# A first layer norm in four parts with its projections behind each part, an early load of q, Gram matrices summed ahead of the logits, and edge weights behind them

### What does this kernel compute?

```python
def _top_p_attention(X, W1, W2, W3):
    q = X @ W1.T @ W2.T
    k = X @ W3.T
    logits = q @ k.T / TAU
    probs = softmax(logits)
    ...                                     # keep the largest probs until they sum to 0.9, per row
    return A / jnp.maximum(A.sum(-1, keepdims=True), 1e-12)

def _L0_gnn_ref(X, S, W1, W2, W3, U1, U2, ln_g, ln_b):
    R = S + eye; R = R / R.sum(-1, keepdims=True)
    Z, Xf, Xa = 0, X, X
    for n in range(2):
        A = _top_p_attention(Xa, W1, W2, W3)
        Xf = R @ Xf
        Xa = A @ Xa
        Z = Z + Xf @ U1[n].T + Xa @ U2[n].T
    return layernorm(X + Z) * ln_g + ln_b

h = relu(layernorm(x));  x = x + _L0_gnn_ref(h, adj, ...)
h = relu(layernorm(x));  x = x + _L1_gnn_ref(h, adj, W, a)   # graph attention over the edges of adj
```

### Which lines change?

x is loaded in four parts of 8 tiles, each normed by itself; the reciprocal root is made by GpSimd in place of ScalarE's Sqrt and VectorE's reciprocal. PE waits for the part that a chunk needs. ScalarE starts seven small loads of constants, and SyncE's queue, in place of ScalarE's, stores the q chunks; it loads the first two pairs of q as soon as the first chunk is stored. The Gram matrix of step 0 is summed in four blocks behind each chunk's projection; that of step 1 in tiles 0 to 7, 8 to 11 and 12 to 19 between the norm, the projection and the q product of step 0's last pair, the rest behind the first logits of step 1. Both use another PSUM bank. The first q of step 1 is loaded within step 0. The two products of the edge weights stand behind the logits of the second tile, and `exps` of the first tile ahead of the second `form_out`.

```diff
+
+        def wide_bank(c):
+            return ps_lg[:, c % 3 // 2, 512 * (c % 3 % 2):512 * (c % 3 % 2) + 512]
+
+        def gram_bank(n):
+            return ps_a[:, 0:D] if n else ps_lg[:, 1, 512:512 + D]
...
         @block.sync
         def _(sp):
-            sp.dma_start(ev[:, 0], x_v).then_inc(s_x, 16)
-            consts = [(w2_sb[0:DA, 0:DA], w2t), (w2_sb[0:DA, DA:2 * DA], w2t),
-                      (w2_sb[DA:2 * DA, 0:DA], w2t), (w2_sb[DA:2 * DA, DA:2 * DA], w2t),
-                      (w13_sb[:, 0:DA], w3t), (w13_sb[:, DA:2 * DA], w1t), (w13_sb[:, 2 * DA:3 * DA], w3t),
-                      (u1_sb[:], u1t.rearrange("s d o -> d s o")), (u2_sb[:], u2t.rearrange("s d o -> d s o")),
-                      (gw_sb[:, 0:D], gat_w), (ga_sb[:], gat_a)]
-            for dst, src in consts:
+            for c in range(4):
+                sp.dma_start(ev[:, 0, 8 * c:8 * c + 8], x_v[:, 8 * c:8 * c + 8]).then_inc(s_x[c], 16)
+            for dst, src in ((u1_sb[:], u1t.rearrange("s d o -> d s o")), (u2_sb[:], u2t.rearrange("s d o -> d s o")),
+                             (gw_sb[:, 0:D], gat_w), (ga_sb[:], gat_a)):
...
                 sp.wait_ge(tp_full, ring["form", NP * n + g - 2, 0] + 1)
                 load_q(n, g)
 
+            def store_q_wide(c):
+                sp.wait_ge(i_last_out, c + 1)
+                sp.dma_start(q_dram[0, 2 * c:2 * c + 2].rearrange("g k i -> k g i"),
+                             q_wide[c % 2][0:DA].rearrange("k (g i) -> k g i", i=256)).then_inc(s_qi[c % 2], 16)
+
+            store_q_wide(0)
+            store_q_wide(1)
+            sp.wait_ge(s_qi[0], 16)
+            for g in range(2):
+                load_q(0, g)
+            for c in range(2, NT // 4):
+                store_q_wide(c)
+            for u in range(2):
+                load_adj(0, u)
             for k in range(2):
                 sp.wait_ge(s_qi[k], 16 * (NT // 8))
-            for g in range(2):
-                load_q(0, g)
-            for u in range(2):
...
                         for j in range(2):
                             sp.dma_start(xf_nat[:, j:NT - 2:2, 0:D],
                                          z_dram[1, 0:NP - 1, :, j, :].rearrange("g p d -> p g d")).then_inc(xf_load, 16)
+                        sp.wait_ge(lg_full, 2 * NT)
+                        sp.wait_ge(tp_full, ring["form", NP - 1, 0] + 1)
+                        sp.wait_ge(q_store, 16 * (NP - 1))
+                        for k in range(2):
+                            load_q(1, k)
                 if n == 0:
                     sp.wait_ge(q_store, 16 * NP)
-                    for g in range(2):
-                        load_q(1, g)
                     load_zx(0)
...
                             pl.memset(coef[:, n, power, 4 * k + of_l:4 * k + of_l + 1], sign * c)
             pl.tensor_copy(form[0:DA, DA:2 * DA], ident[0:DA, 0:DA]).then_inc(s_coef, 1)
             pl.drain()
+
+            roots, newton = cum[:, 0, 0:NT], cum[:, 1, 0:NT]
+            for c in range(4):
+                part = slice(8 * c, 8 * c + 8)
+                pool.wait_ge(s_var, c + 1)
+                pl.tensor_tensor(roots[:, part], st_a[:, part], half_minus[:, 0:1].to_broadcast([P, 8]), ALU.pow)
+                pl.drain()
+                pl.tensor_tensor(newton[:, part], roots[:, part], roots[:, part], ALU.mult)
+                pl.drain()
+                pl.tensor_tensor(newton[:, part], newton[:, part], st_a[:, part], ALU.mult)
+                pl.drain()
+                pl.tensor_scalar(newton[:, part], newton[:, part], -0.5, 1.5, ALU.mult, ALU.add)
+                pl.drain()
+                pl.tensor_tensor(st_b[:, part], roots[:, part], newton[:, part], ALU.mult).then_inc(s_root, 1)
 
...
         @block.scalar
         def _(act):
             sc = nc.scalar
-            act.wait_ge(s_var, 1)
-            sc.activation(st_b, st_a, ACT.Sqrt).then_inc(s_std, 1)
+            for dst, src in ((w13_sb[:, 0:DA], w3t), (w13_sb[:, DA:2 * DA], w1t), (w13_sb[:, 2 * DA:3 * DA], w3t),
+                             (w2_sb[0:DA, 0:DA], w2t), (w2_sb[0:DA, DA:2 * DA], w2t),
+                             (w2_sb[DA:2 * DA, 0:DA], w2t), (w2_sb[DA:2 * DA, DA:2 * DA], w2t)):
+                act.dma_start(dst, src).then_inc(s_const, 16)
...
                 if c >= 2:
                     act.wait_ge(s_qi[c % 2], 16 * (c // 2))
                 sc.copy(q_wide[c % 2][0:DA], accum[c % 2][0:DA, :]).then_inc(i_last_out, 1)
-                act.wait_ge(i_last_out, c + 1)
-                act.dma_start(q_dram[0, 2 * c:2 * c + 2].rearrange("g k i -> k g i"),
-                              q_wide[c % 2][0:DA].rearrange("k (g i) -> k g i", i=256)).then_inc(s_qi[c % 2], 16)
 
             h_out(0)
             for c in range(NG):
                 if c + 1 < NG:
                     h_out(c + 1)
-                rows, off = rows_of(2 * c), rows_off(2 * c)
-                bank = ps_lg[:, c // 2 % 2, 512 * (c % 2):512 * (c % 2) + 512]
+                rows, off, bank = rows_of(2 * c), rows_off(2 * c), wide_bank(c)
                 act.wait_ge(i_prod, c + 1)
                 sc.activation(k_t[rows, 512 * (c % 4):512 * (c % 4) + 512], bank[rows], ACT.Copy,
                               accum_out=k_part[rows, 0, c % 4:c % 4 + 1]).then_inc(i_prod_out, 1)
...
             def gram_out(n):
                 m = 5 * n
                 act.wait_ge(m_full, m + 1)
-                sc.copy(xn_t[:, 0:D], ps_r[:, 0:D]).then_inc(m_out, 1)
+                sc.copy(xn_t[:, 0:D], gram_bank(n)).then_inc(m_out, 1)
                 act.wait_ge(m_full, m + 2)
                 sc.copy(xn_t[:, D:D + DA], ps_r[:, D:D + DA]).then_inc(m_out, 1)
                 act.wait_ge(m_full, m + 3)
                 act.wait_ge(s_coef, 2)
                 sc.activation(form[0:DA, 0:DA], ps_r[0:DA, D + DA:D + 2 * DA], ACT.Copy, scale=1.0 / N
                               ).then_inc(m_out, 1)
-                if n == 0:
-                    act.wait_ge(m_full, 4)
-                    sc.copy(xn_t[:, 256:256 + D], ps_r[:, 256:256 + D]).then_inc(m_out, 1)
-                    act.wait_ge(m_full, 5)
-                    sc.copy(gw_sb[:, D:D + 2], ps_r[:, 384:386]).then_inc(m_out, 1)
+
+            def ends_weights_out():
+                act.wait_ge(m_full, 4)
+                sc.copy(xn_t[:, 256:256 + D], ps_r[:, 256:256 + D]).then_inc(m_out, 1)
+                act.wait_ge(m_full, 5)
+                sc.copy(gw_sb[:, D:D + 2], ps_r[:, 384:386]).then_inc(m_out, 1)
 
...
             for n in range(STEPS):
                 gram_out(n)
                 form_out(NP * n)
+                exps(tile_no(n, 0, 0))
                 form_out(NP * n + 1)
-                exps(tile_no(n, 0, 0))
+                if n == 0:
+                    ends_weights_out()
                 for s in range(16):
                     work(n, -1, s)
...
-            def inverse(k):
-                dve.wait_ge(s_std, k)
-                v.reciprocal(st_c, st_b)
-                v.drain()
-
-            def rectified(dst, src):
-                return v.scalar_tensor_tensor(dst, src, 0.0, bc(st_c), ALU.max, ALU.mult)
+                return col.unsqueeze(2).to_broadcast([P, 8, D])
+
+            def center(c):
+                part = slice(8 * c, 8 * c + 8)
+                dve.wait_ge(s_x[c], 16)
+                v.tensor_reduce(st_a[:, part], ev[:, 0, part], AX.X, ALU.add)
+                v.drain()
+                v.tensor_scalar(st_c[:, part], st_a[:, part], 1.0 / D, None, ALU.mult)
+                v.drain()
+                v.tensor_tensor(ev[:, 0, part], ev[:, 0, part], bc(st_c[:, part]), ALU.subtract)
+                v.drain()
+                v.tensor_tensor(ev[:, 1, part], ev[:, 0, part], ev[:, 0, part], ALU.mult)
+                v.drain()
+                v.tensor_reduce(st_c[:, part], ev[:, 1, part], AX.X, ALU.add)
+                v.drain()
+                v.tensor_scalar(st_a[:, part], st_c[:, part], 1.0 / D, LN_EPS, ALU.mult, ALU.add).then_inc(s_var, 1)
+
+            def rectified(c):
+                part = slice(8 * c, 8 * c + 8)
+                dve.wait_ge(s_root, c + 1)
+                v.scalar_tensor_tensor(h_nat[:, part, 0:D], ev[:, 0, part], 0.0, bc(st_b[:, part]), ALU.max, ALU.mult
+                                       ).then_inc(s_h, 1)
...
-            dve.wait_ge(s_x, 16)
-            center(ev[:, 0], ev[:, 0])
-            inverse(1)
-            rectified(h_nat[:, :, 0:D], ev[:, 0]).then_inc(s_h, 1)
+            center(0)
+            for c in range(4):
+                if c < 3:
+                    center(c + 1)
+                rectified(c)
 
...
             def under(T):
                 j, k = T % 2, T % 4
                 dve.wait_ge(hi_ready, T + 1)
+                if T == 0:
+                    for stored in s_qi:
+                        dve.wait_ge(stored, 16 * (NT // 8))
                 v.scalar_tensor_tensor(w_buf[:, 0:N], exps_of(T), hi[:, k:k + 1], exps_of(T), ALU.is_le, ALU.mult,
```

(89 more changed lines are left out.)

### What does the profiler show before the change?

How to read it: one execution, slowest core, us unless ns; L and a number is a source line. 1 busy time by engine, 2 the same in 40 slices (tenths; PEclk the granted TensorE clock), 3 DMA queues, 4 the chain that set the end, 5 groups by cost and what they waited for, 6 DMA issues and landing times.

```text
span 2561.2 us, 44067 instructions
## 1 busy us (share of the span) xinstructions
PE 2036.5 (80%) x15407; PEld 1782.0 (70%) x15407; DVE 2010.9 (79%) x3784; ACT 1852.7 (72%) x2917; POOL 763.8 (30%) x1525
## 2 busy tenths in 40 slices
PE   3659999999998996188877787788488792899998
PEld 1338788788877894067767676677377791888888
DVE  3499888888888831678788878888988824999996
ACT  3588788877888733999988789789399621666665
POOL 0135232433234201333433542544244301111110
PEclk9679999999999997589989899899799895999999
DMA  2102222222222332012332234233233336455451
GB/s 57 40 20 91 91 90 95 93 91 90 90 95 75 99 116 80 2 53 69 65 78 74 73 79 79 73 77 77 38 77 75 96 95 201 173 192 193 175 195 59
DMA packets 73983, 235.88 MB, mean 92 GB/s; under 512 B 11376, under 2 KB 52208, under 8 KB 53232
## 3 DMA queue, kind: packets, MB, share of 16 engines
q1 hardware_dynamic: 72560, 231.61, 30.3%
q10 hardware_dynamic: 1152, 1.05, 0.2%
HBM read 220.30 MB, written 12.34 MB: 91 GB/s over the span
## 4 chain that ended last, share of the span: by engine, by line
PE 43%; ACT 20%; DVE 13%; issue 10%; DMA 5%; DVEq 4%; ACTq 4%; SPq 0%; POOL 0%; POOLq 0%
PE ps_lg L1461 5%; PE ps_tp L1507 5%; PE ps_a L1532 5%; ACT unread L752 4%; PE ps_a L1517 4%; PE ps_r L1658 4%; PE ps_r L1517 4%; PE ps_r L1532 4%; PE ps_a L1658 4%; ACT e_ring L719 4%; DMA adj_ring<-in_adjt 3%; PE ps_lg L1647 3%; DVE cand L1137 2%; ACT at_ring L824 2%; DVE e_ring L1055 2%
## 5 line engine op out<-in xcount | busy, mean ns | idle before, releaser
L824 ACT COPY at_ring<-ps_tp 128x512 f32<-128x512 f32 x512 | 288.2, 578 | 285.1 <-PE ps_tp L1507 280.6
L1461 PE MATMUL ps_lg<-k_t,q_cur 64*128 64x512 f32 x1024 | 291.4, 692 | 188.2 <-DVE e_ring L1055 174.9
L752 ACT ACTIVATE unread<-e_ring,minus,rate 128x4096 uint8<-128x4096 f32 x108 | 410.6, 3802 | 5.0 <-issue 0.6
L1507 PE MATMUL ps_tp<-ident,e_ring 128*128 128x128 f32 x1728 | 279.3, 287 | 115.4 <-ACT at_ring L824 115.4
L1055 DVE TENSOR_SCALAR_CACHE_REDUCE e_ring<-ps_lg 128x2048 f32<-128x2048 f32 x108 | 247.5, 2291 | 154.1 <-PE ps_lg L1461 148.9
L1137 DVE MAX8 cand<-w_buf 128x8 f32<-128x256 f32 x1024 | 340.1, 410 | 0.1
L1507 PEld LDWEIGHTS ps_tp<-ident,e_ring 128*128 128x128 f32 x1728 | 206.5, 147 | 184.2 <-ACT at_ring L824 138.5
L541 POOL TENSOR_SCALAR tgt<-zrow 128x1 f32<-128x1 f32 x64 | 126.3, 1974 | 608.9 <-ACT e_ring L719 486.0
L1461 PEld LDWEIGHTS ps_lg<-k_t,q_cur 64*128 64x128 f32 x1024 | 98.3, 206 | 293.5 <-DVE e_ring L1055 178.9
L1130 DVE SCALAR_TENSOR_TENSOR w_buf<-e_ring,hi 128x4096 f32<-128x4096 f32 x54 | 242.1, 4483 | 72.2 <-ACT hi L815 63.9
L1256 DVE SCALAR_TENSOR_TENSOR e_ring<-e_ring,vst 128x4096 f32<-128x4096 f32 x49 | 217.9, 4482 | 22.4 <-issue 22.4
(11 more groups left out here) (360 smaller groups left out, 4816.9 us busy)
## 6 DMA issues: line engine op xcount, KB each, us to landing
adj_ring<-in_adjt SPq DMA_DIRECT2D x128, 1024.0 KB, 5.1
e_ring<-in_adj SPq DMA_DIRECT2D x16, 2048.0 KB, 7.6
adj_ring<-in_adj SPq DMA_DIRECT2D x16, 2048.0 KB, 7.6
q_cur<-q_scratch SPq DMA_DIRECT2D x64, 64.0 KB, 2.3
z_scratch<-z_out SPq DMA_DIRECT2D x16, 128.0 KB, 1.7
k_t<-z_scratch SPq DMA_DIRECT2D x16, 128.0 KB, 2.1
k_t<-in_x SPq DMA_DIRECT2D x16, 128.0 KB, 2.2
x_scratch<-k_t SPq DMA_DIRECT2D x16, 128.0 KB, 5.3
```

The source lines that it names most:

```text
L752: sc.activation(unread[:], exps_of(T), (ACT.Relu, ACT.Sign)[kind], bias=minus1[:], scale=rate[:, k:k + 1], accum_out=sums[:, k, kind:kind ...
L824: sc.copy(at_ring[:, i % 4, :], ps_tp[:, use % 2, :]).then_inc(tp_out, 1)
L1461: mm = t_.matmul(ps_lg[:, u, 512 * c:512 * c + 512], q_cur[rows, g % 2, P * j:P * j + P], k_t[rows, col:col + 512], start=True, stop=True)
L1507: mm = t_.transpose(bank[:, P * i:P * i + P], exps_of(T)[:, P * blk:P * blk + P], ident[:])
```

### How long did it take before?

| what | value |
|---|---|
| time, median of 3 runs (lowest, highest) | 2568.04 us (2562.99, 2568.91) |
| the profiled execution: its time, its span | 2563.01 us, 2561.2 us |
| mean granted TensorE clock of the profiled execution | 0.913 |
| busy share of the span: PE, DVE, ACT, POOL | 80%, 79%, 72%, 30% |
| chain that ended last: PE, ACT, DVE, issue, DMA | 43%, 20%, 13%, 10%, 5% |
| start: logits of one half tile copied out by DVE (L1055) | 2.29 us |
| start: ScalarE's copies per 512-row chunk (L659, L677, L681, L665) | 0.59, 0.59, 0.58, 0.58 us |
| start: the chain's pieces "ACTq L667" between chunks, one per chunk | 0.58 us |
| start: DVE's whole-width operations on 4096 elements per partition (five) | 4.42 to 4.44 us each |
| chain, first transposes (L1425) start; last copy of q (L665) starts | 34.94 us; 61.09 us |
| PE granted clock, 45 to 60 us; 60 to 75 us; 970 to 980 us; 980 to 989 us | 1.00; 0.66; 0.83; 0.52 |
| POOL, small operations of one kind on 128x2 (L597), mean of 32 | 714 ns |

### What happened to the run time?

Run time went down by 0.61%.

The kernel after the change took 2553.18 us (median of 6 runs, 2547.10 to 2554.75) beside 2567.09 us for the kernel before (6 runs, 2562.99 to 2571.28): ratio 0.9939, 95% interval 0.9927 to 0.9950, faster by 14 us. The forecast was 2513 us, with a range of 2500 to 2530. Single moments are compared in the traces, where such a difference between sets stays in.

What follows compares the result with a forecast made beforehand. The prediction took the start and the turn to step 1 as stretches where nothing overlaps, bounded by a serial chain of waits. Gains of 42 + 14 - 1 = 55 us gave 2513 us, range 2500 to 2530.

Steps and rivals of the forecast that it cites:

- the start: Up to the first exponentials: nothing overlaps, so loading x in four parts brings the exponentials from 91.5 to near 49, 42 us earlier.
- the turn from step 0 to step 1: Step 0's last matmul to step 1's exponentials, 36.4 us: q's trip goes and the Gram matrix shrinks, together about 14 us less.
- Behind both stretches the pipeline is unchanged, and nothing there waited for the old start: After the start and after the turn: all that follows shifts by what is taken out, keeping the 55 us.
- The last part of h: Norm in the start: VectorE's wide operations keep their 22 us in quarters, the last part being ready near 31 us.
- the last two need about 2.5 us each of ScalarE copies: Projections in the start: six chunks hidden behind the norm, the last two about 2.5 us each plus a fill.
- The sum: Whole kernel: 42 us from the start plus 14 from the turn, less 1 for the edge weights, is 55 us.
- the forecast 40: Start: the first logits begin near 40 us instead of 67.1, q being loaded already.
- the first half tile of logits: Start, from logits to exponentials: two half tiles of logits at 2 us and two copies at 2.3 us.
- The edge weights: Start: the edge weights come back on ScalarE later, costing about 1 us.
- The trip of q through DRAM, 6 us, goes: Turn to step 1: the wait for q's way through DRAM, 6 us, disappears.
- The Gram term: Turn: of the 8.1 us Gram matrix, 20 of 32 tiles fill PE's waits, costing about 2 us; the other 12 take 3.
- The rival: TensorE's clock: granted mean falls from 0.913 by 0.06, PE's 43% grows over 70 us, 2585 us; chance of slower 0.02.

### Why the change gained 14 us and not 55

The main cause. The moments below are those of VectorE's first compare with the threshold in a pair of tiles; pairs 0 to 15 are step 0, 16 to 31 step 1. By the traces the change had gained 31.4 us at the first pair of step 1 and only 10.9 us at its last. The larger part of that loss comes from the norm's new reciprocal root: it rounds h differently, and three more pairs of tiles go a longer way through VectorE, which costs 15 to 24 us. Of the 45 us that the traces miss of the forecast, another 15 were missing in the start and 6 in the turn from step 0 to step 1. The prediction ended its sum with "Behind both stretches the pipeline is unchanged, and nothing there waited for the old start". This step failed: it gave the new root's effect on the values no term. The pipeline's program is unchanged, but which way it takes depends on the data. A pair of tiles in which some row has two equal values at the border of its kept set takes VectorE through a replace (4.4 us) and a compare (4.5 us) for each tile, and through some 6 us of small operations and waits, instead of one pass each. The change makes the root on GpSimd, with a power and a correction step, instead of with ScalarE's Sqrt and VectorE's reciprocal. With it three more pairs of step 1 (22, 26 and 31) took the long way: seven instead of four. Shown from both sides: the old root in the changed kernel gave the old four pairs and a ratio of 0.9854 to the kernel before, where the change has 0.9939; the new root alone in the kernel before gave the seven pairs and 1.0095, 25 us, of which 8 are a slower start. With the power alone, the changed kernel again had the four pairs and took 2536.12 us beside 2573.86 (0.9852).

How much the three pairs cost is known only roughly. By the ratios of the change and of the power alone it is 0.0087 of the time, 22 us; between the traces of these two it is 15 us; from the new root in the kernel before it is 17 us by the times and some 24 by the traces (from 12.0 us later at pair 22 to 36.5 at the end). The kernel before itself took 6.8 us more in the experiments' set of runs than in the set of the change, about as much as these figures differ by. It is not the correction step as such: the power scaled by 1 + 2^-20 made a fifth pair go the long way, another one. That the rows were opened by equal values is read from the code and from the missing searches; no run looked at the rows.

The start. The forecast was 42 us, less 1 for the edge weights; the first compare came 25.8 us earlier, 2.5 of which were gone by pair 15, the last of step 0; no run explains these 2.5. The direction was right: x in parts let VectorE start at 5.3 us (forecast 4), and q was there before the logits. The last part of h was ready at 34.95 us and not near 31; PE, which got to it at 38.4 us, did not wait for it. The term mis-sized was the projections: "the last two need about 2.5 us each of ScalarE copies", six chunks being hidden behind the norm. They were not hidden. PE works in its own order, and the third chunk's transposes, which stand ahead of the first q product, waited for the second part of h until 24.2 us. From there PE was busy for 26.2 of the 27 us to 51 us, 3.44 us for each chunk: transposes, two products of 512 columns, and the 0.9 us of Gram matmuls that the change put there. The sum had put these Gram matmuls at nothing. The first logits started at 51.3 us instead of the forecast 40, which is 11 of the missing 15 us. From there to the exponentials it took 10.9 us instead of 9, the first half tile of logits taking 3.3 us and not 2. With the Gram matrix put back behind the logits, a chunk took 2.54 us and the logits started at 48.2 us, but the first compare came 1.6 us later: the Gram sum was moved and hardly hidden. The edge weights, forecast at 1 us, took about 3.5. They held the first threshold: the exponentials ended at 66.0 us and the next ScalarE step of that tile stood at 70.0 us, behind the copy of the weights. Putting them later gave 4.2 us at the first pair, and these were lost again by the second.

The turn. The forecast was 14 us, though the terms it names come to 9: 6 for q's trip, and 8.1 less 2 and 3 for the Gram matrix. By the traces pair 16 gained 8.1 us on pair 15, and the stretch from step 0's last product to the exponentials became 9.7 us shorter, near the 9 by luck, since its parts are others. "The trip of q through DRAM, 6 us, goes" failed: the first logits came 2.3 us sooner behind the last product. The load of q stands in SyncE's queue behind an adjacency load that waits for step 0's last product, and behind 1.9 MB of xf; its issue began at 953.5 us and q landed at 960.9, 12.4 us after the last product. The Gram term held: the matmuls behind the logits fell from 8.1 to 3.8 us, where the prediction had allowed 5 (2 in PE's waits and 3 behind them). The other 3.1 us lie between the Gram matmuls and the exponentials, where the change also moved the exponentials ahead of the second `form_out`; the prediction has no term for them. I had read the new place of the load and not what stands ahead of it in its queue. With q put ahead of those loads, the stretch took 18.5 us, where before the change it took 36.2 and the forecast was 22: there PE worked without a gap from the last product to the end of the Gram matmuls. The logits took 1.9 us in place of 3.8, at a granted clock of 1.00 in place of 0.50. In the changed kernel the landing of those q loads took 3.4 to 7.0 us, 2.1 to 2.2 in the kernel before. By the Trainium skill, page DMA: Bandwidth & Descriptors, section Queues, rings and completion order, each DMA engine consumes the descriptors of a ring in ring order; that agrees with small loads that land late behind a large one of the same queue.

The rival. The prediction's strongest way to the other side was that a start without pauses is paid back in TensorE's clock, with a mean lower by 0.06. It was not: the mean is 0.911 against 0.913 before, and with the power alone it is 0.916.

The sum, between the traces: 15 us short in the start (25.8 for 41), 2.5 lost in step 0, 6 short in the turn (8.1 for 14), 20.5 lost in step 1 behind pair 16 (from 31.4 to 10.9) and 1 more lost by the end: 45 of 55. Of the 20.5, 15 are the long way of pairs 22 and 26 by the trace of the power alone; that kernel, with the four pairs of the kernel before, lost some 6 us there too, and these stay open. The traces leave 9.9 us where the times give 14, as the profiled execution of the kernel before was 4 us below its median.

### What carries over to other kernels?

Where a kernel branches on its data, a change of the rounding anywhere ahead of the branch can change the time: count how often each way is taken before and after, and compare the time only between equal counts. Three extra pairs here cost 15 to 24 us, more than the whole turn gave. A load that is moved up is early only if nothing ahead of it in its queue waits for the end of the stage; and work put into another engine's in-order stream is hidden only as far as that engine had idle time there.

### What did the runs show of the hardware?

GpSimd's power is slow and not flat in the width: 1.67 to 2.55 us on 8 columns of 128 partitions, 5.4 us on 32 columns, where a product of the same size takes 0.20 to 0.25 us. The other operations of the root took longer while VectorE worked on the next part. In the kernel after, timeline of POOL, first part and last part:

```profile
12.77 0.83 POOL L538 TENSOR_TENSOR cum<-cum 128x8 f32<-128x8 f32 x1
13.74 1.16 POOL L540 TENSOR_TENSOR cum<-cum,cand 128x8 f32<-128x8 f32 x1
```

```profile
32.43 0.20 POOL L538 TENSOR_TENSOR cum<-cum 128x8 f32<-128x8 f32 x1
32.78 0.20 POOL L540 TENSOR_TENSOR cum<-cum,cand 128x8 f32<-128x8 f32 x1
```

Beside the first two VectorE ran operations on two operands (L1046 multiplies a tile by itself), and beside the last two it was idle:

```profile
12.31 1.23 DVE L1044 TENSOR_TENSOR e_ring<-e_ring,cand 128x1024 f32<-128x1024 f32 x1
13.62 1.23 DVE L1046 TENSOR_TENSOR e_ring<-e_ring 128x1024 f32<-128x1024 f32 x1
```

The Trainium skill, page SBUF — State Buffer, section SBUF: two separate sides, says that VectorE, with two SBUF inputs, and GpSimd take one pair of ports by turns, each for a whole instruction. The trace agrees: each of the two slow operations ended some 0.05 us behind the VectorE operation beside it (13.60 and 13.54 us, 14.90 and 14.85 us).
